# Half of the vectors W1 a moved from TensorE to VectorE, and the last low parts of the last head's sum computed later

## The edit

TensorE's W1 a covers heads 0 and 1 only: six steps, one in each of the blocks 0 to 5, with its products in the block after. Heads 2 and 3 become 24 dot products of 128 x 512 on VectorE, three in each of the blocks 2 to 9, between the block's first ten and last ten one-hots; the vectors a are loaded as rows spread over 128 partitions. In the last head's sum, the low parts of blocks 7, 8 and 9 are computed after the columns are made, TensorE waits for them only before tile 7 of the next stage, and of `y_row` and `x_row` the first third is copied out first, `y_row`'s rest after the second exponential.

```diff
-W1T_STEPS = 2 * KD
+W1T_STEPS = KD
+DOT_BLOCKS = {b: range(3 * (b - 2), 3 * (b - 1)) for b in range(2, T)}
+LATE_LOW = 3
...
+                    if b == 0:
+                        for j, a in enumerate((L0_a1s, L0_a1d)):
+                            sp.dma_start(a1_rows[:, j, :], a[2:4, :].rearrange("(o h) f -> o (h f)", o=1).broadcast_to([128, 2 * HID])
+                                         ).then_inc(a1_rows_in, 16)
...
                 act.wait_ge(maxed, 2 * n["mp"] + 2)
-                row(x_row, P, n, 0, X_BANKS)
                 act.wait_ge(t_ready, n["gat"])
-                row(y_row, P, n, 1, Y_BANKS)
...
+                part(x_row, X_BANKS, 0)
+                act.wait_ge(row_mm, n["rows"] + 2)
+                part(y_row, Y_BANKS, 0).then_inc(first_parts, 1)
+                part(x_row, X_BANKS, 1)
+                part(x_row, X_BANKS, 2).then_inc(row_ready, 1)
...
+                    if c == 0 and kind == "gat" and width == BW and not made and s == 1:
+                        rest_of_columns(n)
...
                     if later:
                         one_hots(b, 0)
+                    dots(b)
                     with dve.Fori(0, turns) as i:
                         one_hots(b, i * TURN + TURN)
...
+                def dot(i):
+                    k, h, j = i // 4, i % 4 // 2, i % 2
...
+                    if i:
+                        dve.wait_ge(w1_dot, i)
+                    nc.vector.tensor_tensor_reduce(
+                        out=a1_dots_out[:].bitcast(BF16)[:, 0:HID], in0=w1_rows[:, k, (2 + h) * HID:(3 + h) * HID],
+                        in1=a1_rows[:, j, h * HID:(h + 1) * HID], scale=1.0, scalar=0.0, op0=ALU.mult, op1=ALU.add,
+                        accum_out=wa8[:, k, 2 * (2 + h) + j:2 * (2 + h) + j + 1]).then_inc(w1_dot, 1)
...
-                    if t:
+                    if t and t - 1 < T - LATE_LOW:
                         low_half(t - 1)
...
-                    if t == T - 1:
-                        low_half(T - 1)
...
+                columns(after_last(n))
+                for t in range(T - LATE_LOW, T):
+                    low_half(t)
...
-                    if later:
-                        wa8_columns(b)
-                    if before is not None:
-                        w1_blocks(before)
+                    if 1 <= b <= KD:
+                        wa8_columns(b - 1)
                     for k in range(OH, TURN):
                         add(done, r, k, k, False)
-                    if before is not None:
-                        wa8_columns(before)
...
-                    if after is not None:
-                        w1_blocks(after)
+                    if b < KD:
+                        w1_blocks(b)
                     add_loops(b, r)
...
                 graph_blocks_unrolled(block)
-                w1_blocks(T + 1)
                 turned(T - 1, 1)
-                wa8_columns(T + 1)
...
+                        if first and layer == 0 and s == T - LATE_LOW:
+                            pe.wait_ge(fold_low, T + 2)
+                            pe.wait_ge(ones_set, 2 * T)
```

More of the change, by code:

```diff
@@ L201, in build @@
         assert 2 * 8 * 128 <= RING * TW
-        a1_in_rows = at("a1_in_rows", [2 * HEADS * KH, 128], F32, offset=y_row_at)
+        a1_in_rows = at("a1_in_rows", [2 * HEADS * KH, 128], F32, offset=bias_at)
+        a1_rows = at("a1_rows", [128, 2, 2 * HID], F32, offset=x_row_at + 2 * HEADS * KH * 4 + 32)
+        a1_dots_out = at("a1_dots_out", [128, HID // 2], F32, offset=bias_at + 1024)
+        assert 2 * HEADS * KH * 4 + 32 + 4 * HID * 4 <= tb_at - x_row_at
         a1_col = at("a1_col", [128, 2, HEADS * KH], F32, offset=x_row_at)
@@ L290, in build @@
         sum_in, sum_added = [sem(f"sum_in{i}") for i in range(4)], [sem(f"sum_added{i}") for i in range(2)]
+        a1_rows_in, w1_dot = sem("a1_rows_in"), sem("w1_dot")
         a1_in, a1_mm, a1_out = sem("a1_in"), sem("a1_mm"), sem("a1_out")
@@ L302, in build @@
         maxed, step, xy_ready, amax_ready = sem("maxed"), sem("step"), sem("xy_ready"), sem("amax_ready")
+        first_parts = sem("first_parts")
         c_chunk = [sem(f"c_chunk{i}") for i in range(2)]
@@ L343, in after_heads, with after_last @@
             return dict(n, q=n["q"] - T, rows=n["rows"] - 3, mp=n["mp"] - T // 2, ml=n["ml"] - 1, step=n["step"] - 6, xy=n["xy"] - 1)
+        def after_last(n):
+            return dict(n, mp=n["mp"] + T // 2, step=n["step"] + 3, rows=n["rows"] + 1)
         def input_begun(eng, n):
@@ L503, in graph_blocks_unrolled, with w1t_step @@
                 block(b, b % 2, b > 0, b // 2)
-        def w1t_steps(b):
-            return {0: (0, 1), T - 1: (T, None)}.get(b, (None, b + 1))
+        def w1t_step(b):
+            return b if b < KD else None
         def product_bank(r, then):
@@ L990, in wa8_columns_out @@
                     act.wait_ge(wa8_mm, u + 1)
-                    nc.scalar.activation(wa8[:, u // 2, HEADS * (u % 2):HEADS * (u % 2 + 1)], ps[:, 6, 0:HEADS],
-                                         ACT.Copy).then_inc(wa8_out, 1)
+                    nc.scalar.activation(wa8[:, u, 0:HEADS], ps[:, 6, 0:HEADS], ACT.Copy).then_inc(wa8_out, 1)
                 def block(b, r, later, _):
-                    before, after = w1t_steps(b)
-                    if later:
-                        wa8_columns_out(b)
-                    if before is not None:
-                        w1_turned_out(before)
-                        wa8_columns_out(before)
+                    if 1 <= b <= KD:
+                        wa8_columns_out(b - 1)
                     if later:
@@ L1003, in block @@
                     turned(b, b, 0, 6)
-                    if after is not None:
-                        w1_turned_out(after)
+                    if b < KD:
+                        w1_turned_out(b)
                     act.wait_ge(ct_summed, b + 1)
@@ L1022, in graph @@
                 graph_blocks_unrolled(block)
-                w1_turned_out(T + 1)
                 turned_out(T - 1, 1)
-                wa8_columns_out(T + 1)
                 act.wait_ge(ct_out, T)
@@ L1272, in columns, with part, rest_of_columns @@
                 act.wait_ge(maxed, 2 * n["mp"] + 2)
-                row(x_row, P, n, 0, X_BANKS)
                 act.wait_ge(t_ready, n["gat"])
-                row(y_row, P, n, 1, Y_BANKS)
+                def part(dest, banks, j):
+                    w = min(4, T - 4 * j) * P
+                    return nc.scalar.activation(dest[:P, 4 * P * j:4 * P * j + w], ps[:P, banks[j], 0:w], ACT.Copy)
+                act.wait_ge(row_mm, n["rows"] + 1)
+                part(x_row, X_BANKS, 0)
[3 more added lines that the diff above has]
+                part(x_row, X_BANKS, 2).then_inc(row_ready, 1)
+            def rest_of_columns(n):
+                part = None
+                for j in (1, 2):
+                    w = min(4, T - 4 * j) * P
+                    part = nc.scalar.activation(y_row[:P, 4 * P * j:4 * P * j + w], ps[:P, Y_BANKS[j], 0:w], ACT.Copy)
+                part.then_inc(row_ready, 1)
             def tiles(n, c, kind, width, hook, made=0):
@@ L1477, in graph, with block @@
                 count = dve.value_load(params[0:1, 3:4], min_val=WIN, max_val=ECP)
-                def block(b, r, later, _):
+                def block(b, r, later, _, dots):
                     if later:
                         one_hots(b, 0)
+                    dots(b)
                     with dve.Fori(0, turns) as i:
@@ L1487, in block, with dots @@
                     dve.sem_inc(held, 1)
-                graph_blocks(dve, block)
+                def dot(i):
+                    k, h, j = i // 4, i % 4 // 2, i % 2
+                    if i == 0:
+                        dve.wait_ge(a1_rows_in, 32)
+                    if i % 4 == 0:
+                        dve.wait_ge(rows_in[k], 16)
+                    if i:
[4 more added lines that the diff above has]
+                        accum_out=wa8[:, k, 2 * (2 + h) + j:2 * (2 + h) + j + 1]).then_inc(w1_dot, 1)
+                def dots(b):
+                    for d in DOT_BLOCKS.get(b, ()):
+                        dot(d)
+                graph_blocks_unrolled(lambda b, r, later, i: block(b, r, later, i, dots))
                 dve.wait_ge(ct_out, T)
@@ L1957, in along @@
                 dve.wait_ge(maxed, 2 * n["mp"] + 2)
-                dve.wait_ge(row_ready, n["rows"])
+                if layer == 0:
+                    dve.wait_ge(first_parts, 1)
+                else:
+                    dve.wait_ge(row_ready, n["rows"])
                 def joined(c, bank):
@@ L2017, in along @@
                 for c in range(NC2):
+                    if layer == 0 and c == 1:
+                        dve.wait_ge(row_ready, n["rows"])
                     tiles(n, c, kind, BW, c * BW, False, lambda s: hook(c, s), made=0 if c or layer == 0 else MADE[kind])
@@ L2031, in none @@
                 pass
```

(25 more changed lines are left out.)

## The computation

```python
def _gat_layer(x, src, dst, W, a_src, a_dst, b, heads, d_out, concat):
    N = x.shape[0]
    h = (x @ W).reshape(N, heads, d_out)
    as_n = jnp.einsum('nhd,hd->nh', h, a_src)
    ad_n = jnp.einsum('nhd,hd->nh', h, a_dst)
    e = jax.nn.leaky_relu(as_n[src] + ad_n[dst], NEG_SLOPE)
    e_max = jax.lax.stop_gradient(jax.ops.segment_max(e, dst, num_segments=N))
    ex = jnp.exp(e - e_max[dst])
    denom = jax.ops.segment_sum(ex, dst, num_segments=N)
    alpha = ex / (denom[dst] + 1e-16)
    msg = alpha[:, :, None] * h[src]
    out = jax.ops.segment_sum(msg, dst, num_segments=N)
    ...
h = _gat_layer(x, src, dst, W1, a1_src, a1_dst, b1, HEADS, HID, True)
h = jax.nn.elu(h)
out = _gat_layer(h, src, dst, W2, a2_src, a2_dst, b2, 1, OUT_DIM, False)
```

## The kernel as it stood

| | |
|---|---|
| time, median of 3 (lowest to highest) | 1915.07 us (1913.41 to 1915.64) |
| profiled execution: time, span | 1908.44 us, 1906.7 us |
| mean granted TensorE clock | 0.983 |
| TensorE busy | 1805.1 us, 95% |
| VectorE busy | 1237.5 us, 65% |
| ScalarE busy | 776.3 us, 41% |
| first one-hot product to the end of the last L2096 of the count stretch | 12.49 to 185.76 us |
| last product of the sum to the first L2470 product | 921.91 to 939.49 us |

### One profiled run, no edit

How to read it: one execution, slowest core, us unless ns; L and a number is a source line. 1 busy time by engine, 2 the same in 40 slices (tenths; PEclk the granted TensorE clock), 3 DMA queues, 4 the chain that set the end, 5 groups by cost and what they waited for, 6 DMA issues and landing times.

```text
span 1906.7 us, 30415 instructions
## 1 busy us (share of the span) xinstructions
PE 1805.1 (95%) x9905; PEld 1663.8 (87%) x9905; DVE 1237.5 (65%) x2274; ACT 776.3 (41%) x1485; POOL 260.1 (14%) x276
## 2 busy tenths in 40 slices
PE   6999999999999999999799999999999999999996
PEld 5887678988897999888799999699979999999995
DVE  6886769577866867795777357359815687343354
ACT  2334346444544554463455233234412454333221
POOL 1000024103311421240000000003300012000000
PEclk9999999999999999999899999999999999999998
DMA  3554321631271136112233314221102223021032
GB/s 80 168 149 119 90 34 34 145 97 35 71 161 38 39 88 148 36 50 107 90 95 94 100 47 131 70 82 56 33 20 94 66 85 113 8 72 31 26 99 87
DMA packets 107342, 151.83 MB, mean 80 GB/s; under 512 B 48457, under 2 KB 71169, under 8 KB 106455
## 3 DMA queue, kind: packets, MB, share of 16 engines
q1 hardware_dynamic: 98743, 118.91, 21.0%
q0 software_dynamic: 8480, 31.49, 7.5%
HBM read 112.62 MB, written 37.76 MB: 79 GB/s over the span
## 4 chain that ended last, share of the span: by engine, by line
PE 63%; DVE 13%; issue 8%; ACT 3%; DMA 1%; DVEq 1%; ACTq 0%; POOL 0%; SPq 0%; PEldq 0%
PE ps L2328 16%; PE ps L2470 14%; PE ps L2389 10%; PE ps L2192 9%; PE ps L2297 9%; DVE tb L1843 3%; DVE tb L1850 3%; DVE p_tall L1856 2%; PE ps L2174 2%; ACT p_tall L1288 1%; PE ps L2254 1%; DVE ev L1910 1%; DVE ot L1918 1%; PE ps L2152 1%; ACT tb L1282 0%
## 5 line engine op out<-in xcount | busy, mean ns | idle before, releaser
L2389 PE MATMUL ps<-p_tall,h_hi 125*128 125x418 f32 x1500 | 409.0, 360 | 25.9 <-DVE p_tall L1856 15.3
L2389 PEld LDWEIGHTS ps<-p_tall,h_hi 125*128 125x128 f32 x1500 | 278.5, 190 | 44.1 <-DVE p_tall L1856 19.3
L2470 PE MATMUL ps<-h_hi,p_tall 125*125 125x384 f32 (+2 forms) x1200 | 266.9, 342 | 14.8 <-ACT p_tall L1288 6.0
L2389 PE MATMUL ps<-p_tall,h_lo 125*128 125x418 f32 x840 | 273.0, 354 | 0.0
L2470 PEld LDWEIGHTS ps<-h_hi,p_tall 125*125 125x125 f32 (+1 forms) x1200 | 213.9, 187 | 20.2 <-issue 9.4
L2328 PE MATMUL ps<-w_hi,ys_hi 128*125 128x384 f32 x600 | 204.4, 341 | 4.6 <-PE ps L2470 1.8
L1282 ACT ACTIVATE tb<-tb,s 125x418 f32<-125x418 f32 (+1 forms) x224 | 129.4, 585 | 189.5 <-DVE tb L1843 189.3
L2328 PE MATMUL ps<-w_lo,ys_hi 128*125 128x384 f32 x600 | 203.5, 339 | 0.0
L2328 PE MATMUL ps<-w_hi,ys_lo 128*125 128x384 f32 x600 | 202.9, 338 | 0.0
L926 POOL TENSOR_TENSOR acc<-acc,tb 125x418 f32<-125x418 f32 x135 | 166.2, 1231 | 203.1 <-DVE tb L1850 194.3
L2470 PE MATMUL ps<-h_lo,p_tall 125*125 125x384 f32 (+2 forms) x800 | 190.3, 339 | 0.0
(11 more groups left out here) (200 smaller groups left out, 2954.7 us busy)
## 6 DMA issues: line engine op xcount, KB each, us to landing
c_in<-counts_dram SPq DMA_DIRECT2D x180, 102.1 KB
mask_in<-masks_dram SPq DMA_DIRECT2D x60, 305.2 KB
ws<-in_L_gnn_W_dram SPq DMA_DIRECT2D x46, 384.0 KB, 3.8
heads_dram<-add POOLq DMA_DIRECT2D x30, 375.0 KB, 6.1
y_dram<-ev POOLq DMA_DIRECT2D x30, 375.0 KB, 4.3
ev<-y_dram SPq DMA_DIRECT2D x30, 375.0 KB
ev<-in_x_dram SPq DMA_DIRECT2D x20, 375.0 KB
w_rows<-in_L_gnn_W_dram SPq DMA_DIRECT2D x6, 1024.0 KB, 13.2
```

The source lines that it names most:

```text
L2389: last = pe.matmul(ps[:, first_bank(fb, c) + f, 0:TW], h_view((h_hi, h_lo)[a], width)[:, s, f * 128:(f + 1) * 128], (p_hi, p_lo)[b][:, s % ...
L2470: last = pe.matmul(ps[:P, bank + 2 * r + j, 0:w], tile[:, r * P:(r + 1) * P], h[:, j * HALF:j * HALF + w], start=(start and m == 0), stop= ...
```

## Forecast, written ahead of the run

The prediction took TensorE to set the pace of the count stretch, with VectorE having under 3 us a block to spare. It summed 6 + 2.7 + 2.3 + 0.6 + 1.9 = 13.5 us to 1901.5 us, range 1896 to 1907 us.

## On the chip

Faster: a run takes 0.73% less time than it did.

| | before | after |
|---|---|---|
| time, median (lowest to highest), 4 executions each | 1914.57 us (1913.41 to 1915.64) | 1901.42 us (1900.06 to 1903.56) |
| ratio, 95% interval | | 0.9927 (0.9913 to 0.9942) |
| profiled execution: time, span | 1908.44, 1906.7 us | 1900.06, 1898.4 us |
| TensorE busy, VectorE busy | 1805.1, 1237.5 us | 1788.0, 1253.3 us |
| start of the scores (36 products ahead of the first head) | 186.34 us | 171.86 us |

The kernel became 13.15 us faster by the medians. The two traces are only 8.3 us apart, since the profiled execution of before was a short one: with the later runs the kernel before took 1908.66 to 1918.91 us in 17 executions.

The account below looks back on a forecast made before the run.

Parts of the forecast that it names:

- main step: Count stretch: TensorE sets the pace, and six of twelve W1 a steps leave it; VectorE pays for the dots.
- one term was too small: Blocks 6 to 8 of the count stretch: VectorE becomes the limit, so only 0.6 us is gained together.
- one step was left out: Between count stretch and first head product: the forecast had no term here and carried its sum through unchanged.
- one term had the wrong sign: After the last head's sum: two low parts leave the path to the next stage, a gain of 1.9 us.
- late low parts: After the last head's sum: 1.95 us leaves the path; copying thirds gains 0.8 us but loses it again; 1.9 us.
- Block 0: Start of the count stretch: one W1 a step with its waiting, transposes and products goes, 6 us off.
- Blocks 1 to 5: Count stretch: each keeps a W1 a step and its 15.58 us; dots in 2 to 5 hide under TensorE.
- Blocks 6 to 8: Count stretch: VectorE becomes the limit, dots costing 2.7 us a block; about 0.2 us a block gained, 0.6 us together.
- Block 9 and the end of the stretch: Count stretch's end: two steps less, one VectorE limit more, about 2.7 us; the last step's tail gives 2.3 us.
- The way to a slower kernel: Count stretch: a dot stalls VectorE 2 us, eight blocks lose 25 us, time near 1930 us; chance of slower 0.03.

## Afterwards

### Why the prediction was right, and where it was wrong

The predicted time, 1901.5 us, was met within 0.1 us. Its main step held: six W1 a steps fewer on TensorE shorten the count stretch. That the number was met so closely is in part luck, for one term was too small, one step was left out, and one term had the wrong sign.

**The main cause.** The gain is that TensorE has six fewer W1 a steps (eight transposes and sixteen small products each) in the count stretch, in which it set the pace, while VectorE does their work in its pauses as 24 dot products; the scores behind the stretch started at 171.86 us and not at 186.34 us. With this part of the change alone the kernel took 1899.87 us against 1913.61 us (ratio 0.9933, 0.9914 to 0.9952); with the other part alone, the late low parts, 1916.28 us (ratio 1.0011, 0.9997 to 1.0024).

**Block 0.** The prediction took 6 us off for the step that stood in the middle of this block. In the two traces it is 6.10 us (the loops products that end the block began at 36.18 us, now at 30.08 us). The step taken out had waited 2.91 us for W1 and then for ScalarE. In the trace of the kernel with the late low parts alone, which has the old count stretch, the same point came at 39.88 us, at a lower TensorE clock (0.67 from 20 to 40 us, against 0.83 and 1.00 in the two halves); in six traces of the new stretch it came between 29.73 and 30.99 us. By these the old block 0 cost 5.2 to 10.2 us more, which can explain why the medians are further apart (13.15 us) than the two traces (8.3 us); that is argued from two old traces, not shown. The Trainium skill, "TensorE: Matmul & The Clock Gate", section "What's actually happening", says that the number of matmuls at the lower clock at the start of a kernel differs between executions of that kernel. The two old traces, of kernels alike in this stretch, show such a difference: 5.56 us at a granted clock of 1.00 and 8.35 us at 0.65 for the same thirty products.

**Blocks 1 to 5.** The prediction gave them no change, and that was right: 15.58 us a block before and after, with three dots in each of blocks 2 to 5 hidden behind TensorE.

**Blocks 6 to 8.** The prediction made VectorE the limit there and let only 0.6 us be gained in the three. The mechanism was right for two of them and the size was off. VectorE does set the pace of blocks 7 and 8: without the dots they fell from 14.47 and 14.93 us to 13.36 us. But three dots took 2.1 to 2.2 us, not 2.7 us, so a VectorE block is at most 14.93 us and not 15.4 us (without the dots 12.7 us, as forecast, though the 3.05 us from which the forecast took it make 12.2 us when taken four times), and block 6, with no transposes of W1 left, was TensorE's at 14.70 us. The three gave 2.63 us (46.73 less 44.10 us).

**Block 9 and the end of the stretch.** Forecast were 2.7 and 2.3 us, for two steps less and for the last step's tail; 3.04 and 2.70 us came. With these the scores started 14.48 us sooner, where the terms added up to 11.6 us.

**The step left out: from the count stretch to the heads.** The prediction carried its sum to the end of the kernel without looking at what stands between. That step failed: the first head product started only 10.75 us sooner. Part of the 14.48 us lay on TensorE alone. The path that sets the first product runs over ScalarE, whose last copy of counts came 12.73 us sooner (183.20 to 170.47 us), and the work from there to the last row of scores kept about its length (18.73 and 18.47 us). So TensorE waits 4.96 us for that row, 0.93 us before. After this longer wait the sixteen small products and what follows took 6.55 us where they had taken 4.31 us: their first six ran at a granted clock of 0.53, before the change at 1.00. With one store moved behind the loads of W2, or two others shrunk, the first of two W2 pieces that ScalarE needs ahead of that row came 3.1 and 3.3 us after its issue and not 5.9 us, but the second piece came at 188.00 and 187.45 us, and TensorE still waited 3.84 and 3.91 us.

**The late low parts.** The prediction took two low parts, 1.9 us, off the path from the last sum to the next stage. This step failed. The two columns did come 1.88 us sooner, and copying the rows by thirds took 0.81 us off, but the products that spread the columns into rows ran 0.68 us longer (the first twenty at a granted clock of 0.51, before at 0.62), and the first product with counts came 3.24 us later: the DMA queue issues the count loads only after the last low part, and VectorE waited 3.43 us for them. The stretch from the sum to the next stage grew from 17.25 to 18.48 us. With the loads moved ahead of that wait it was 15.73 us, 1.52 us less than before and most of the 1.9 us forecast. That wait protects the sum's buffers, into which weights are loaded later, and not the counts; it had been free only as long as the low parts came first. A further 0.9 us went right behind: from the next stage's first product to TensorE's next pause it took 23.46 us before and 24.35 us after the change, and from 2.5 to 5 us into it the granted clock was 0.91 before and 0.57 after.

**How the parts add up.** In the two traces the lead is 14.48 us at the scores, 10.75 us at the first head product, 11.44 us at the end of the last sum, 10.21 us at the next stage's first product and 8.3 us at the end. So a stretch that gained more than forecast, a loss behind it of 3.7 us and a term of the wrong sign leave 8.3 us, well under the forecast 13.5 us. The medians reach 13.15 us because the profiled execution of before was 6.1 us shorter than its median, and that of after only 1.4 us. The kernel before's 17 later executions run from 1908.66 us at a mean granted clock of 0.985 to 1918.91 us at 0.978; that this spread comes from block 0 is not shown. The way to a slower kernel that the prediction named, a dot that stalls VectorE 2 us, did not occur: a dot took 0.69 to 0.73 us.

### What to carry to other kernels

When work is moved later on one engine, look up who else waits for it: here the queue that loads the next stage's data did, and what is a gain of 1.5 us with the loads issued ahead was a loss of 1.2 us. A shift of one engine's end is not yet a shift of the next stage; follow each of the engines that feed it. And in moving work to an engine with little to spare, put it where it fills the other's pause: three dots in a block of 15.58 us cost nothing, and in one of 13.36 us 1.1 to 1.6 us. When a forecast is met, add up the parts in the traces too: here they came to 8.3 us and not to the 13.15 us of the medians.

### What the runs showed of the hardware

A store of counts (305 KB in pieces of 250 bytes) could take longer than a block. In the changed kernel the one issued at 146.53 us held up ScalarE's next copy until 161.96 us, 15.4 us later, with loads and another store running beside it; the blocks took 14.5 to 14.9 us. Without the dots, with blocks of 13.36 us, it was 15.7 us (145.76 to 161.42 us), and the store after it 6.9 us (162.78 to 169.64 us). So the stores come close to the pace of the stretch. The Trainium skill, "DMA: Bandwidth & Descriptors", section "Specifications", asks for 512 bytes and more for the full rate; no run here tries larger pieces.

How fast TensorE ran after a pause differed with the granted clock, between its two levels (1.00 is 2.4 GHz, 0.50 is 1.2 GHz). The six products behind ScalarE's last row of scores took 2.33 us at 1.00 after 0.93 us of idling (the kernel before), 3.17 us at 0.72 after 1.87 us (with the late low parts alone), 4.23 us at 0.53 after 2.33 us (without the dots) and 4.05 to 4.50 us at 0.50 to 0.56 after 3.8 to 5.0 us (the other five kernels). The length of the pause alone does not settle it: at the end of the last head's sum the twenty products that spread the first column took 3.81 us at 0.62 after 7.05 us of idling before the change, and 4.50 us at 0.51 after 5.17 us with it.
